# Batch variance of a Hankel convolution from a covariance matrix instead of from the convolved chunks

## The edit

The pixels of an image are now four units: three of two chunks each and one of a single chunk (index 4, the one that is stored). For the three large units, y is not formed in the first pass. The normalised input minus its channel mean is split in halves as before, each half is turned by a DMA transpose from SBUF to SBUF (pixels onto partitions), and TensorE accumulates the 512 x 512 covariance in four PSUM banks from 14 matmuls for each block of 128 pixels (an upper triangle; the products high by high, high by low, low by high). Once for each pair VectorE adds the banks into SBUF. The stored chunk is formed with 48 matmuls, copied and counted. At the end of the pass, the variance is worked out from the covariance by float32 matmuls with the Hankel matrix and a product and reduction on VectorE; the mean comes from the channel means. ScalarE normalises a whole unit per channel tile in one instruction. The functions `sum_x`, `make_sum_hi`, `seed`, `both` and `low_and_high` of the first pass are gone. The second pass is the same, but for the addresses of its buffers and the waits at its start.

```diff
+STORE_LAG = 4
+UNIT_CHUNKS = ((0, 1), (2, 3), (4,), (5, 6))
+DIRECT = 2
...
+        GW = CT * W2
+        DW = CT * N // 2
...
+        g_split = [halves(i * GW, GW).rearrange("p (a t n) -> p a t n", a=2, t=CT) for i in range(2)]
+        d_split = halves(2 * GW, 2 * DW).rearrange("p (a t n) -> p a t n", a=2, t=CT)
+        turned = [halves(2 * GW + 2 * DW + i * GW, GW).rearrange("p (a t b c) -> p a t b c", a=2, t=CT, b=BLOCKS)
+                  for i in range(2)]
+        DIFF0 = 2 * GW + 2 * DW
+        diffs = arena[:, DIFF0:DIFF0 + 2 * DCOLS].rearrange("p (a u) -> p a u", a=2)
+        taps = arena[:, DIFF0 + 2 * DCOLS:DIFF0 + 2 * DCOLS + TAPS]
...
+        gram_sum = y_sb[:, 1].rearrange("p t n -> p (t n)")
+        product = y_sb[:, 0].rearrange("p t n -> p (t n)")[:, 0:3 * 512].rearrange("p (i n) -> p i n", i=3)
...
+        def unit_cols(u):
+            return slice(UNIT_CHUNKS[u][0] * N, (UNIT_CHUNKS[u][-1] + 1) * N)
+
+        def unit_split(h, u):
+            return d_split if u == DIRECT else g_split[(GRAMS * h + GRAM_OF[u]) % 2]
...
+            def load_unit(m, u):
+                h = m % 2
+                sp.dma_start(xbuf[:, h, :, unit_cols(u)], x_v[m // 2][h][:, :, unit_cols(u)]).then_inc(x_unit_in[h][u], 16)
+
+            def store_y(m):
+                sp.wait_ge(y_moved, CT * (m + 1))
+                sp.dma_start(y_v[m // 2][m % 2], y_sb[:, 0]).then_inc(y_out, 16)
...
+            sp.wait_ge(w_ready, 1)
+
+            for m in range(B):
+                for u in range(UNITS):
+                    n, g = UNITS * m + u, GRAMS * m + GRAM_OF[u]
+                    if u != DIRECT:
+                        sp.wait_ge(hi_ready, n + 1)
+                        if g >= 2:
+                            sp.wait_ge(gram_done, g - 1)
+                        sp.dma_start_transpose(turned[g % 2][:, 0].rearrange("p t b c -> p (t b) c"),
+                                               g_split[g % 2][:, 0].rearrange("p t n -> p (t n)")).then_inc(hi_turned[g % 2], 16)
+                    sp.wait_ge(lo_ready, n + 1)
+                    sp.wait_ge(lo1_ready, n + 1)
+                    if m + 2 < B:
+                        load_unit(m + 2, u)
+                    else:
+                        for k in UNIT_CHUNKS[u]:
+                            load_x(0, 0, (m % 2) * NCH + k)
+                    if u != DIRECT:
+                        sp.dma_start_transpose(turned[g % 2][:, 1].rearrange("p t b c -> p (t b) c"),
+                                               g_split[g % 2][:, 1].rearrange("p t n -> p (t n)")).then_inc(lo_turned[g % 2], 16)
+                if m >= 1:
+                    store_y(m - 1)
+            store_y(B - 1)
...
-            def count_x(j, l):
-
-                h, k = l // NCH, l % NCH
-                dve.wait_ge(x_in[h][k], 16 * (j + 1))
-                for ct in range(CT):
-                    last = v.bn_stats(x_stats[:, h, ct, k, :], xbuf[:, h, ct, cols(k)])
+            def count_x(j, h, u):
+
+                dve.wait_ge(x_unit_in[h][u], 16 * (j + 1))
+                for k in UNIT_CHUNKS[u]:
+                    for ct in range(CT):
+                        last = v.bn_stats(x_stats[:, h, ct, k, :], xbuf[:, h, ct, cols(k)])
                 return last
...
+                v.scalar_tensor_tensor(coef[:, h, 1, :], gm_ps, -1.0, coef[:, h, 0, :], ALU.mult, ALU.mult)
+                v.scalar_tensor_tensor(coef[:, h, 2, :], x_mv[:, :, 0], -1.0, coef[:, h, 0, :],
                                        ALU.mult, ALU.mult).then_inc(coef_ready, 1)
-
-            def make_lo(h, k, place, n):
+                dve.wait_ge(coef_ready, image + 1)
+                v.tensor_tensor(centre[:, :, image], coef[:, h, 1, :], coef[:, h, 2, :], ALU.subtract)
+
+            def make_lo(j, h, u):
+                n, turn = UNITS * (2 * j + h) + u, turn_of(j, h, GRAM_OF[u])
+                at = unit_split(h, u)
+                if u != DIRECT and not (type(turn) is int and turn == 0):
+                    dve.wait_ge(lo_turned[slot_of(h, GRAM_OF[u])], 16 * turn)
                 dve.wait_ge(hi_ready, n + 1)
-                v.tensor_tensor(split[:, place, 1, 0:LO_DVE], xbuf[:, h, 0:LO_DVE, cols(k)],
-                                split[:, place, 0, 0:LO_DVE],
+                v.tensor_tensor(at[:, 1, 0:LO_DVE], xbuf[:, h, 0:LO_DVE, unit_cols(u)], at[:, 0, 0:LO_DVE],
                                 ALU.subtract).then_inc(lo_ready, 1)
...
+            def count_y(m, ots):
+                for ot in ots:
+                    ps = banks[ot % 3][:, 0:N]
+                    if ot == 0 and not (type(m) is int and m == 0):
+                        dve.wait_ge(y_out, 16 * m)
+                    dve.wait_ge(y_done, CT * m + ot + 1)
+                    v.tensor_copy(y_sb[:, 0, ot, :], ps).then_inc(y_moved, 1)
+                    v.bn_stats(y_stats[:, ot, m, :], ps).then_inc(y_counted, 1)
+
+            def sum_gram(j):
+                dve.wait_ge(gram_done, PG * (j + 1))
+                if not (type(j) is int and j == 0):
+                    dve.wait_ge(gram_summed, CT * j)
+                else:
+                    dve.wait_ge(gram_cleared, 1)
+                for b, width in enumerate(GRAM_COLS):
+                    v.tensor_tensor(in_sum((b, 0), width), grams[b][:, 0:width], in_sum((b, 0), width),
+                                    ALU.add).then_inc(gram_summed, 1)
...
+            def window(j, h, first=False, last=False):
+                m = 2 * j + h
+                links[0], links[1] = prologue_links + PER_IMAGE * m, 0
+                j1, h1 = j + (h + 1) // 2, 1 - h
+                make_lo(j, h, 0)
+                if not last:
+                    count_x(j1, h1, 2)
+                if h == 0 and not first:
+                    sum_gram(j - 1)
+                make_lo(j, h, 1)
+                if not last:
+                    link(count_x(j1, h1, 3))
+                    channel_moments(h1)
+                if not first:
+                    count_y(m - 1, (0, 1, 2))
+                make_lo(j, h, 2)
+                if not (last or (type(m) is int and m + 2 >= B)):
+                    count_x(j + 1, h, 0)
+                if not first:
+                    count_y(m - 1, (3,))
+                make_lo(j, h, 3)
+                if not (last or (type(m) is int and m + 2 >= B)):
+                    count_x(j + 1, h, 1)
+                if not last:
+                    coefficients(m + 1, h1)
+                    assert links[1] == PER_IMAGE
+
+            window(0, 0, first=True)
+            window(0, 1)
...
+            window(PAIRS - 1, 0)
+            window(PAIRS - 1, 1, last=True)
...
+            sum_gram(PAIRS - 1)
+            dve.wait_ge(gram_summed, CT * PAIRS)
+            for i in range(CT):
+                row = in_sum(ROW_AT[i], P)
+                last = v.scalar_tensor_tensor(row, in_sum(DIAG_AT[i], P), 0.5, row, ALU.mult, ALU.add)
+            last.then_inc(gram_whole, 1)
+            count_y(B - 1, range(CT))
+
...
+                v.tensor_tensor(product[:, i % 3], grams[ot][:, :], hankel[:, ot * P:ot * P + 512],
+                                ALU.mult).then_inc(v_used, 1)
+                dve.wait_ge(v_used, i + 1)
+                v.tensor_reduce(quad[:, ot:ot + 1], product[:, i % 3], AX_X, ALU.add).then_inc(quad_part, 1)
...
+            link(v.scalar_tensor_tensor(b_var[:, :], v_sum[:, :], 1.0 / (B * S), m_mv[:, :, 1], ALU.mult, ALU.add))
...
+            def window(j, h):
+                for u in range(UNITS):
+                    n, turn = UNITS * (2 * j + h) + u, turn_of(j, h, GRAM_OF[u])
+                    at = unit_split(h, u)
+                    if u != DIRECT and not (type(turn) is int and turn == 0):
+                        pool.wait_ge(lo_turned[slot_of(h, GRAM_OF[u])], 16 * turn)
                     pool.wait_ge(hi_ready, n + 1)
-                    p.tensor_tensor(split[:, PLACES[l], 1, LO_DVE:CT], xbuf[:, h, LO_DVE:, cols(k)],
...
+            window(0, 0)
+            window(0, 1)
+            with pool.Fori(1, PAIRS) as j:
+                window(j, 0)
+                window(j, 1)
...
+            def split_unit(j, h, u):
+                m = 2 * j + h
+                n, turn = UNITS * m + u, turn_of(j, h, GRAM_OF[u])
+                at = unit_split(h, u)
+                bias = 1 if u == DIRECT else 2
                 for ct in range(CT):
-                    last = a.activation(xbuf[:, h, ct, cols(k)], xbuf[:, h, ct, cols(k)], ACT.Identity,
-                                        bias=coef[:, h, 1, ct:ct + 1], scale=coef[:, h, 0, ct:ct + 1])
+                    xt = xbuf[:, h, ct, unit_cols(u)]
+                    last = a.activation(xt, xt, ACT.Identity, bias=coef[:, h, bias, ct:ct + 1],
+                                        scale=coef[:, h, 0, ct:ct + 1])
                 last.then_inc(g_ready, 1)
-
...
+                if u == DIRECT:
+                    if not (type(m) is int and m == 0):
```

(183 more changed lines are left out.)

232 lines of the change are left out of this document (93 added, 139 removed).

## The program it belongs to

```python
kernel = conv[:, 0, 0][idx]          # idx[o, c] = o + c
g = (x - group_mean) / sqrt(group_var + 1e-5)
y = einsum('bchw,oc->bohw', g, kernel)
y = (y - mean(y, (0, 2, 3))) * rsqrt(var(y, (0, 2, 3)) + 1e-5)
out = x + relu(y * gamma + beta)
```

## Baseline

| | before |
|---|---|
| median of three runs | 3050.41 us |
| the profiled execution's own time | 3058.74 us |
| its span in the trace | 3056.8 us |
| busy: TensorE (PE), VectorE (DVE) | 2894.2 us (95%), 2912.5 us (95%) |
| busy: ScalarE (ACT), GpSimd (POOL) | 2577.7 us (84%), 2296.8 us (75%) |
| moved by DMA | 677.00 MB, mean 221 GB/s |

### Its profile

The page is one execution under the profiler, slowest core; times in us unless marked ns, Lnnn a source line. Parts: engine busy times, 40 slices in busy tenths (PEclk is TensorE's granted clock), DMA queues, the critical chain, the costliest instruction groups (busy, mean ns, idle before and its releaser), DMA issues. The chain is left out here.

```text
span 3056.8 us, 51569 instructions
## 1 busy us (share of the span) xinstructions
PE 2894.2 (95%) x15239; PEld 1486.8 (49%) x15239; DVE 2912.5 (95%) x4578; ACT 2577.7 (84%) x3459; POOL 2296.8 (75%) x1188
## 2 busy tenths in 40 slices
PE   4999999999999999999998999999999999999998
PEld 2555555555555555555553444444444444444444
DVE  7999999999989999999958999999999999999998
ACT  4888888888888888888886888888888888888887
POOL 3988998998998999888994666665655666665665
PEclk9999999999999999999999999999999999999999
DMA  6444444444444444444444899889989888998895
GB/s 228 159 138 154 145 155 145 155 156 143 156 144 156 144 156 156 144 152 137 162 150 155 286 318 324 302 299 324 317 291 316 316 310 299 318 320 300 300 323 205
DMA packets 365564, 677.00 MB, mean 221 GB/s; under 512 B 12880, under 2 KB 357072, under 8 KB 365520
## 3 DMA queue, kind: packets, MB, share of 16 engines
q1 hardware_dynamic: 365520, 676.45, 65.3%
HBM read 441.52 MB, written 234.88 MB: 221 GB/s over the span
## 5 line engine op out<-in xcount | busy, mean ns | idle before, releaser
L801 PE MATMUL y_ps<-split,d_hi 128*128 128x448 f16 x3136 | 1109.6, 354 | 100.0 <-DVE y_ps L515 93.1
L802 PE MATMUL y_ps<-split,d_hi 128*128 128x448 f16 x3136 | 1108.8, 354 | 0.0
L803 PE MATMUL y_ps<-split,d_lo 128*128 128x448 f16 x3136 | 1108.5, 353 | 0.0
L626 POOL TENSOR_TENSOR split<-work,split 128x896 f16<-128x896 f32 x192 | 417.3, 2173 | 553.9 <-DVE split L507 553.9
L657 ACT ACTIVATE xbuf<-xbuf,coef 128x448 f32<-128x448 f32 x896 | 608.6, 753 | 0.0
L584 POOL TENSOR_TENSOR work<-xbuf 128x896 f32<-128x896 f32 x224 | 497.5, 2221 | 83.8 <-ACT xbuf L657 83.8
L598 POOL TENSOR_TENSOR split<-xbuf,split 128x896 f16<-128x896 f32 x224 | 526.1, 2349 | 0.0
L801 PE MATMUL y_ps<-split,w_hi 128*128 128x448 f16 x1472 | 520.1, 353 | 6.1 <-DVE y_stats L364 6.0
L364 DVE BATCH_NORM_STATS2 y_stats<-y_ps 128x6 f32<-128x448 f32 x896 | 516.2, 610 | 4.1 <-PE y_ps L803 4.1
L801 PEld LDWEIGHTS y_ps<-split,d_hi 128*128 128x128 f16 x3136 | 311.6, 99 | 427.2 <-DVE y_ps L515 141.1
L802 PE MATMUL y_ps<-split,w_hi 128*128 128x448 f16 x1472 | 519.3, 353 | 0.0
(11 more groups left out here) (89 smaller groups left out, 3636.7 us busy)
## 6 DMA issues: line engine op xcount, KB each, us to landing
xbuf<-x SPq DMA_DIRECT2D x448, 896.0 KB, 6.5
out<-xbuf SPq DMA_DIRECT2D x224, 896.0 KB, 5.1
y_scratch<-y_sb SPq DMA_DIRECT2D x32, 896.0 KB, 4.3
y_sb<-y_scratch SPq DMA_DIRECT2D x32, 896.0 KB, 6.7
work<-conv SPq DMA_DIRECT2D x1, 511.5 KB, 7.8
work<-conv SPq DMA_DIRECT2D x1, 448.0 KB, 8.4
gmats<-group_mats SPq DMA_DIRECT2D x1, 128.0 KB, 7.9
gam<-gamma SPq DMA_DIRECT2D x1, 2.0 KB, 7.8
```

What stands on the lines that cost most here:

```text
L626: p.tensor_tensor(split[:, r % SPLITS, 1, CH:CT], g2[:, r % 2, CH:], split[:, r % SPLITS, 0, CH:CT], ALU.subtract).then_inc(lo3_ready, 1)
L801: t.matmul(ps, w[0][:, tile], hi, start=(c == 0 and not add), stop=False, skip_group_check=add)
L802: t.matmul(ps, w[0][:, tile], lo, start=False, stop=False, skip_group_check=add)
L803: last = t.matmul(ps, w[1][:, tile], hi, start=False, stop=(c == CH - 1), skip_group_check=add)
```

## Timing with the edit

New time over old: 1.0294, so slower.

| | before | after |
|---|---|---|
| median (each of 4 runs) | 3053.27 us | 3141.23 us |
| lowest and highest | 3049.79 to 3059.65 us | 3140.5 to 3152.45 us |
| span of the profiled execution | 3056.8 us | 3139.2 us |

A fourth run of the kernel before (3056.14 us) moves its median from 3050.41 to 3053.27 us. The kernel became slower: by the medians it takes 88 us more, and the ratio is 1.0294, with a 95% interval of 1.0264 to 1.0324.

A forecast was written before the change was run, and what follows sets the result against it. VectorE was to bound the first pass, in a cycle of about 46.5 us an image, about 65 us less over 32 images; the drain adds 20: 3050 - 65 + 20 = 3005 us, range 2930 to 3260 us.

The forecast's parts named there:

- TensorE bounds the first pass before: First pass before the change: TensorE busy for 1193 of 1200 us, 24.6 images counted, so an image takes 48.7 us.
- TensorE's work falls to 38 to 42 us: First pass, per image: covariance 29 us plus stored chunk 9 us, 38 us; perhaps 42 if 128-column matmuls don't hide weight loads.
- VectorE becomes the limit: First pass after the change: VectorE's counts, low halves, copies, bank sums, moments and coefficients take 37 to 38 us an image.
- The hand-over: Between an image's coefficients and the first high half, VectorE has little to do while ScalarE normalises and rounds, about 8 us.
- that cycle: VectorE's work and its wait for ScalarE's first high half: about 46.5 us an image, 2 us less than before.
- The transposes stay hidden: First-pass DMA: 5.5 MB of transposes an image beside 7.3 MB of loads and stores, all 39 us at about 326 GB/s.
- strongest way to the other side: Transposes at half rate or less, or holding SyncE's in-order queue: 56 us an image, kernel near 3290 us; no separate chance given.
- The drain gives back some 20 us: End of the first pass: last transposes, covariance, float32 products and variance, earlier a pipeline, now add some 20 us.
- GpSimd and ScalarE fall to 17 and 30 us: First pass, work per image after the change: ScalarE about 30 us, GpSimd 17 us.

## Afterwards

### Why the prediction was wrong

The prediction was 3005 us, faster than the 3050 us of before, in a range of 2930 to 3260 us, with a chance of 0.42 for slower. The kernel took 3141.23 us: inside the range, but slower where faster was forecast.

**The main cause.** The first pass became slower because its images are paced by a loop of waits through TensorE, ScalarE, GpSimd and the DMA queue, and not by the work of any engine. An image takes 50.6 us where it took 48.9, although TensorE has only 41.8 us of busy time in it (1295.5 us in 31 images). That makes 52.5 of the 82.4 us between the two profiled spans; 29.0 us more come from a longer end of the first pass. The loop: TensorE forms an image's stored chunk; ScalarE, in program order behind a one-buffer wait on that and a wait for the group means, splits the next image's third large unit; GpSimd makes low halves; the DMA turns them behind 1.8 MB of x in the same queue; TensorE forms the third covariance and the stored chunk. Three changes of order that leave every byte and every operation in place show it. With the load issued behind the transposes instead of ahead of them, the kernel took 3045.85 us; with VectorE's bank sums moved behind the second unit's low halves and the counts of the next image's x, 3060.83 us; with the stored chunk made the last unit, 3078.67 us; with all three, 3002.9 us and 46.1 us an image, 1.6% less than before the change (ratio 0.9839, interval 0.9822 to 0.9855). Halving the loads, with the orders as they were, saved only 1.4 us an image (one run). So full DMA engines were not what made an image 50.6 us long, but they are a limit close below it: with the three orders, halving the loads saved 4.5 us an image (one run).

Point by point:

- **TensorE bounds the first pass before, 48.7 us an image.** Right: 48.9 us, busy for 99% of it.
- **TensorE's work falls to 38 to 42 us.** Right in work. A covariance of seven blocks takes 10.1 us at full clock, 1.45 us a block against 1.39 us by columns. Three of them, the stored chunk (9.1 us) and the group matmuls (0.8 us) make 40 us; the 1.8 us up to the busy time are about what the lower clock costs after a gap.
- **VectorE becomes the limit, with 37 to 38 us of work and an idle time of 8 us at each hand-over of coefficients.** This is the step that failed. VectorE is busy for 29.8 us an image (922.8 us in 31). Its low halves of two chunks take 2.1 us, not the 3.3 us of two old instructions. Those ran beside a GpSimd that was busy for 91% of the time and now is for 35%; that this is the reason isn't shown. The counts of x start every 0.53 us (eight take 4.30 us) though each has a duration of 0.61. The hand-over was sized well: ScalarE's first unit makes VectorE wait 7.37 us. With the measured sizes that cycle is some 37 us, below TensorE's own 41.8 us, so it limits nothing. (Its forecast, 46.5 us, was also about 1 us above its terms, 37 to 38 and 8 us.) But I closed the cycle over VectorE and ScalarE alone, and never followed it through the turned halves back to TensorE and the single buffer of the stored chunk. An image was forecast at 46.5 us and took 50.6. The forecast took 65 us off the first pass for it, and the steady part grew by 52.5 us: 117.5 us of the miss of 136 us.
- **The transposes stay hidden if the DMA engines keep 326 GB/s.** Wrong twice. As latency they are in the loop: from the third unit's high halves (1036.0 us) to its covariance (1052.2 us) are 16.2 us, of which 5.4 us are GpSimd's and most of the rest is the queue, with the load ahead. As load they fill it: the first pass moved 252 GB/s, and 276 at most in any run, not 326. The forecast's strongest way to the other side, 56 us an image from transposes at half the rate or from a held queue, did not come at that price. The queue was held, by one transpose for up to 9 us, but what that cost was set by its place in the loop. By packet time, loads and stores cost 22.5 us for 7.3 MB before (0.46 x 48.9), or 3.1 us a MB; the transposes add 27 us for 5.5 MB (49.6 less 22.5), or 4.9 us a MB, 1.6 times as much. The Trainium skill, "DMA: Bandwidth & Descriptors", section "Latency and other measured facts", gives 261 GB/s as the effective bandwidth of a DMA transpose with a non-contiguous middle dimension, below its figure of 350 to 400 for the contiguous case. By packet time, a transpose here costs more than a copy of the same bytes; its rate alone was not measured, so no run here shows either of the page's figures.
- **The drain gives back some 20 us.** Right in kind, 29 us measured. From the last image's coefficients to the batch coefficients are 109.4 us against 80.4. Up to the last count of the stored chunk it is 78.6 us against 67.0, as the last image's transposes and its third covariance, with a gap of 6.8 us ahead of it, stand before that count. From there it is 30.8 us against 13.4: the float32 matmuls with the Hankel matrix take 8.8 us and those for the mean 3.7 us, the products and reductions on VectorE about 5 us more, none of which was there before. This split is read from the trace; no run isolated it.
- **GpSimd and ScalarE fall to 17 and 30 us.** Measured 18.0 and 26.7 us (557.1 and 827.5 us in 31 images). Right, and without worth, as neither was the limit.

The sign came out wrong because a gain of 2 us an image was argued from one stage's sum, where an error of 4 us an image is 127 us.

### What to carry to other kernels

When a change takes the engine that was the limit off its limit, don't stop at the next engine's sum of work. Write down the loop from one image to the next: each wait on a single buffer, each place where an in-order engine holds a ready step behind a waiting one, and each transfer with its queue position. Its length decides as soon as no engine is full. In such a loop, put the transfer that someone waits for ahead of the prefetch in the queue, and put work that must wait behind work that is ready and that others wait for; here either alone was worth 80 to 95 us of 3141. A DMA share of 0.98 doesn't prove that the DMA engines are the limit: take bytes away and see.

### What the runs showed of the hardware

- SBUF to SBUF transposes of 2-byte data: one of 128 x 3584 float16 (0.92 MB) holds SyncE's queue for 4.2 us with little ahead of it, for 8 to 9 us behind a load of 1.8 MB, and for about 6 us where that load is halved. The DMA row of the page shows them as small packets: 705,616 under 512 bytes, against 12,880 before.
- The DMA share is packet time over 16 engines' time, and it can pass 1. A share of 0.98 was not the ceiling, as the same bytes also ran at 1.07 (276 GB/s) once the waits allowed it.
- A gap of 6.2 us in TensorE's work costs about 2 us more behind it, as the granted clock is then 0.52 for 4 us. In the kernel with the load issued behind the transposes, a gap of 1.8 us was followed by a covariance in 10.1 us, with no such loss, and one of 3.3 us by a covariance in 11.8 us.
- GpSimd's low halves of two chunks (two channel tiles) take 5.43 us in most units, and 3.59 us in every second image's second unit, where VectorE stands idle waiting for the covariance banks. So VectorE's work beside it goes with a longer link in the loop; no run changed that alone.
